# Degrees of a hypergraph layer as two rows of wide matmuls, with wider bias matmuls and matmuls on zeros

### What does this kernel compute?

```python
# layer 1 on each graph: x [512, 256], adj [512, 512]
Xw = x @ Wv + bv
e  = leaky_relu(sj[None, :] + si[:, None] + ab[0], 0.2)     # sj = Xw @ aw[:d], si = Xw @ aw[d:]
T  = adj * exp(e);  T /= T.sum(-1, keepdims=True) + 1e-12
H  = x @ Wk[0] + bk[0] + (T @ x) @ Wk[1] + bk[1] + (T @ T @ x) @ Wk[2] + bk[2]
x  = layernorm(x + relu(H))
# layer 2
Hn = (adj != 0);  w = adj[0, :]
Dn = 1 / (Hn @ w);  Be = 1 / Hn.sum(0)                      # 0 where the sum is 0
conv(v, W, b) = Dn * (Hn @ (Be * (Hn.T @ (v @ W.T)))) + b
h  = layer_norm(relu(conv(x, W1, b1))) * gamma + beta
out = layernorm(x + conv(h, W2, b2) + x)
```

### What does the change do?

The degrees are now made by four matmuls for each graph, with a 128-column window of a padded weight tile as stationary side and 512 columns of the transposed incidence matrix as moving side. They give rows in PSUM; ScalarE copies them to SBUF, and eight transposes turn them back into columns behind blocks 2 and 3 of hop two. Block 2 (no longer block 3) of hop two of graph 1 waits for the first step of VectorE on the degrees. The tiles of the hop biases have 128 rows instead of 64. The constant of the scores is made by two matmuls with two columns each, and VectorE adds `ab`, which is now loaded to all partitions; before, four matmuls and a fifth for `ab` made it. Six matmuls of 512 columns on zeros stand early in TensorE's order. VectorE's order in the stretch of hop two is changed.

```diff
--- before.py
+++ after.py
@@ -52,12 +52,12 @@
 
         vec = sb("vec", [3 * DB, P])
         vcols = sb("vcols", [P, 3 * DB])
-        ab_in, ones_row = sb("ab_in", [1, 1]), sb("ones_row", [1, P])
+        ab_in = sb("ab_in", [P, 1])
         score_const = sb("score_const", [P, 1])
 
         bk_in = sb("bk_in", [KS, D])
-        bk_split = sb("bk_split", [64, D], F32R)
-        bk_ones = sb("bk_ones", [64, P], F32R)
+        bk_split = sb("bk_split", [P, D], F32R)
+        bk_ones = sb("bk_ones", [P, P], F32R)
         b1_row, b2_row, bw_row = (sb(n, [P, w]) for n, w in (("b1_row", HID), ("b2_row", D), ("bw_row", D)))
         minus_half = sb("minus_half", [P, NB])
         table = sb("table", [P, 1])
@@ -72,9 +72,11 @@
         si_col, sj_col = sb2("si_col", [P, NB]), sb2("sj_col", [P, NB])
         si_row = sb2("si_row", [P, N])
         rowsum, rowinv = sb2("rowsum", [P, NB]), sb2("rowinv", [P, NB])
-        w_col = sb2("w_col", [P, NB, 2], F32R)
+        w_pad = sb2("w_pad", [P, P + 2 * NB], F32R)
+        w_col = [b[:, 0:2 * NB].rearrange("p (e s) -> p e s", s=2) for b in w_pad]
 
         deg, dn = sb("deg", [P, 3, NB, G]), sb("dn", [P, NB, G])
+        deg_rows = sb2("deg_rows", [P, N])
         be_count, be = sb2("be_count", [P, NB]), sb2("be", [P, NB])
         stats = [sb2(f"stats{n}_", [P, NB, 6]) for n in range(3)]
         mean_var = [sb2(f"mean_var{n}_", [P, NB, 2]) for n in range(3)]
@@ -128,9 +130,9 @@
         bank_y2, bank_xw = bank[0], bank[1]
         bank_vec = bank[0][2][:, 0:3 * DB]
         bank_score_w = bank[0][3][:, 0:DB * 2].rearrange("p (k s) -> p k s", s=2)
-        bank_const = bank[0][3][:, 300:301]
+        bank_const = bank[0][3][:, 300:302]
         bank_si = bank[0][3]
-        bank_deg = bank[1][3][:, 0:NB * G * 2].rearrange("p (r g s) -> p r g s", g=G, s=2)
+        bank_deg = banks[1][:, 2:4, :].rearrange("p g (r q) -> p r g q", q=P)[:, :, :, 0:2]
         bank_hid = [[b[2], b[3], b[0], b[1]] for b in bank]
         bank_w2, bank_bw = bank[1][2:4], bank_hid[0][0][:, D:2 * D]
 
@@ -168,6 +170,7 @@
         inc_done, inc_t_done, w_steps, be_steps = (
             sem2(n) for n in ("inc_done", "inc_t_done", "w_steps", "be_steps"))
         dn_steps = sem("dn_steps")
+        deg_rows_ps, deg_rows_done = sem("deg_rows_ps"), sem("deg_rows_done")
         m_hi_done, m_lo_done, ut_hi_done, ut_lo_done, z_done, h_done, ht_hi_done, ht_lo_done = (
             sem2(n) for n in ("m_hi_done", "m_lo_done", "ut_hi_done", "ut_lo_done", "z_done", "h_done",
                               "ht_hi_done", "ht_lo_done"))
@@ -204,7 +207,7 @@
             def small_loads():
                 sp.dma_start(vec[0:2 * DB, :], aw.rearrange("(q p) b -> q (p b)", p=P)).then_inc(vec_loaded, DMA)
                 sp.dma_start(vec[2 * DB:3 * DB, :], bv.rearrange("(q p) -> q p", p=P)).then_inc(vec_loaded, DMA)
-                sp.dma_start(ab_in[:, :], ab.rearrange("(a b) -> a b", b=1)).then_inc(vec_loaded, DMA)
+                sp.dma_start(ab_in[:, :], across(ab)).then_inc(vec_loaded, DMA)
                 sp.dma_start(bk_in[:, :], bk).then_inc(bk_loaded, DMA)
 
             def load_adjt(g):
@@ -283,6 +286,10 @@
                 for _ in range(n):
                     nc.tensor.transpose(bank[0][1][:, 0:P], ident[:, :], ident[:, :])
 
+            def fill(n):
+                for _ in range(n):
+                    nc.tensor.matmul(bank[0][1], zeros[:, 0:P], zeros[:, :], start=True, stop=True)
+
             def vector_columns():
                 pe.wait_ge(vec_loaded, 3 * DMA)
                 nc.tensor.transpose(bank_vec, vec[:, :], ident[0:3 * DB, 0:3 * DB]).then_inc(score_ps, 1)
@@ -318,13 +325,11 @@
 
             def score_columns():
                 pe.wait_ge(vcols_done, 1)
-                pe.wait_ge(constants_done, 2)
-                for q in range(2 * DB):
-                    nc.tensor.matmul(bank_const, vcols[:, 2 * DB + q % DB:2 * DB + q % DB + 1].to_broadcast([P, P]),
-                                     vcols[:, q:q + 1], start=(q == 0), stop=False)
-                nc.tensor.matmul(bank_const, ones_row[:, :], ab_in[:, :], start=False, stop=True)
+                halves = vcols[:, 0:2 * DB].rearrange("p (s a) -> p a s", a=DB)
+                for a in range(DB):
+                    nc.tensor.matmul(bank_const, vcols[:, 2 * DB + a:2 * DB + a + 1].to_broadcast([P, P]),
+                                     halves[:, a, :], start=(a == 0), stop=(a == DB - 1))
                 pe.wait_ge(wvt_loaded, DMA)
-                halves = vcols[:, 0:2 * DB].rearrange("p (s a) -> p a s", a=DB)
                 for k in range(DB):
                     last = product(bank_score_w[:, k, :], [(at(wvt_raw, a, k), halves[:, a, :]) for a in range(DB)])
                 last.then_inc(score_ps, 1)
@@ -390,7 +395,7 @@
             def hop_two(g, *blocks):
                 pe.wait_ge(v_done[g], V_FIRST + NB - 1)
                 for r in blocks:
-                    if g == 1 and r == NB - 1:
+                    if g == 1 and r == 2:
                         pe.wait_ge(dn_steps, 2)
                     for j in range(NB):
                         if r == 0:
@@ -401,14 +406,21 @@
                             start=(j == 0), stop=(j == NB - 1))
                     last.then_inc(hop2_ps[g], 1)
 
-            def degrees():
+            def degree_rows():
+                pe.wait_ge(ident_done, 4 + G)
                 pe.wait_ge(v_done[1], V_FIRST + NB - 1)
                 for g in range(G):
                     pe.wait_ge(inc_t_done[g], NB)
                     pe.wait_ge(w_steps[g], 2)
-                    for r in range(NB):
-                        last = product(bank_deg[:, r, g, :], [(at(inc_t[g], e, r), w_col[g][:, e, :])
-                                                              for e in range(NB)])
+                    for e in range(NB):
+                        last = product(bank[1][2 + g][:, :], [(w_pad[g][:, 2 * e:2 * e + P], inc_t[g][:, e, :])],
+                                       start=(e == 0), stop=(e == NB - 1))
+                    last.then_inc(deg_rows_ps, 1)
+
+            def degree_columns():
+                for g in range(G):
+                    pe.wait_ge(deg_rows_done, g + 1)
+                    last = transposes(bank[1][2 + g], [deg_rows[g][:, r * P:(r + 1) * P] for r in range(NB)])
                 last.then_inc(dn_steps, 1)
 
             def edges_of_x(g):
@@ -508,7 +520,9 @@
             zero_banks()
             project_first(0, 0, 1, 2, 3)
             project_first(1, 0, 1, 2, 3)
+            fill(3)
             vector_columns()
+            fill(3)
             add_hop_biases()
             project_first(2, 0, 1)
             score_columns()
@@ -522,8 +536,9 @@
             hop_one(0)
             hop_one(1)
             hop_two(0, 0, 1)
-            degrees()
+            degree_rows()
             hop_two(0, 2, 3)
+            degree_columns()
             hop_two(1, 0, 1, 2, 3)
             edges_of_x(0)
             edges_of_x(1)
@@ -608,6 +623,10 @@
                     act.wait_ge(wa_lo_done, 2)
                     act.wait_ge(wb_lo_done, 3)
                 copy(xw[1][:, r, :], bank_xw[r][:, :], xw_done[1])
+
+            def degree_row(g):
+                act.wait_ge(deg_rows_ps, g + 1)
+                copy(deg_rows[g][:, :], bank[1][2 + g][:, :], deg_rows_done)
 
             def score_row(g):
                 act.wait_ge(si_ps[g], 1)
@@ -749,6 +768,8 @@
             alpha_hi(1, 3)
             v_part_hi(0)
             v_part_hi(1)
+            degree_row(0)
+            degree_row(1)
             x1_part_hi(0, 0, 1, 2, 3)
             x1_part_hi(1, 0, 1, 2, 3)
             m_part_hi(0)
@@ -799,8 +820,7 @@
                 for g in range(G):
                     nc.vector.memset(f32(two_hi[g][:, :, D:D + 1]), 1.0)
                     nc.vector.memset(f32(two_hi[g][:, :, D + 1:DA]), 0.0)
-                nc.vector.memset(minus_half[:, :], -0.5)
-                nc.vector.memset(ones_row[:, :], 1.0).then_inc(constants_done, 1)
+                nc.vector.memset(minus_half[:, :], -0.5).then_inc(constants_done, 1)
 
             def vector_columns():
                 dve.wait_ge(score_ps, 1)
@@ -830,7 +850,9 @@
 
             def score_w_lo():
                 dve.wait_ge(wa_hi_done, 2)
-                nc.vector.tensor_copy(score_const[:, :], bank_const).then_inc(vcols_done, 1)
+                dve.wait_ge(vec_loaded, 3 * DMA)
+                nc.vector.tensor_scalar(score_const[:, :], bank_const[:, 0:1], bank_const[:, 1:2], ab_in[:, :],
+                                        ALU.add, ALU.add).then_inc(vcols_done, 1)
                 lo_of(wa_lo[:, :, D:DA], bank_score_w, wa_hi[:, :, D:DA], wa_lo_done)
 
             def xw_out(r):
@@ -1093,38 +1115,38 @@
             incidence(0, 1, 2)
             first_hop(1)
             second_hop(0, 0)
-            incidence(0, 3)
             residual(0, 0)
+            v_part_lo(1, 0, 1)
             second_hop(0, 1)
```

(28 more changed lines are left out.)

### What does the profiler show before the change?

How to read it: one execution, slowest core, us unless ns; L and a number is a source line. 1 busy time by engine, 2 the same in 40 slices (tenths; PEclk the granted TensorE clock), 3 DMA queues, 4 the chain that set the end, 5 groups by cost and what they waited for, 6 DMA issues and landing times.

```text
span 129.9 us, 2772 instructions; the slowest of 8 cores (127.4 to 129.9 us)
## 1 busy us (share of the span) xinstructions
PE 119.0 (92%) x789; PEld 108.5 (84%) x789; DVE 94.3 (73%) x263; ACT 59.3 (46%) x123; POOL 21.7 (17%) x31
## 2 busy tenths in 40 slices
PE   4999999997899799999999999999999999999900
PEld 4797896984898799999989877778899999999900
DVE  1337458059999989449998799497889952859962
ACT  2743223599996540002125676155636426450360
POOL 4000000000000000020221000000027859910340
PEclk9999779999999999559999999999999999999995
DMA  2999998000009864900000000000000000000044
GB/s 47 242 264 301 318 298 262 13 3 0 0 28 364 172 248 125 203 3 0 0 0 0 8 0 0 0 0 5 3 0 0 0 8 0 0 5 0 0 160 166
DMA packets 7282, 10.53 MB, mean 81 GB/s; under 512 B 475, under 2 KB 3940, under 8 KB 7268
## 3 DMA queue, kind: packets, MB, share of 16 engines
q1 hardware_dynamic: 6836, 9.84, 25.7%
q10 hardware_dynamic: 432, 0.52, 1.8%
HBM read 9.31 MB, written 1.05 MB: 80 GB/s over the span
## 4 chain that ended last, share of the span: by engine, by line
PE 65%; DVE 12%; issue 9%; DMA 4%; ACT 3%; POOL 1%; DVEq 1%; SPq 1%; POOLq 1%; ACTq 0%
PE banks L267 60%; DMA xw<-L_gnn_Wk 4%; PE banks L279 3%; DVE attn L864 2%; DVE big_lo L794 1%; DVE two_lo L794 1%; DVE stats L949 1%; POOL rstd L1260 1%; ACT attn L623 1%; DVE xw L939 1%; DVE xw L922 1%; SPq L201 1%; DVE inc_t L875 1%; ACT two_hi L563 1%; DVE mean_var L944 1%
## 5 line engine op out<-in xcount | busy, mean ns | idle before, releaser
L1260 POOL TENSOR_TENSOR rstd<-var,minus_half 128x2 f32<-128x2 f32 x12 | 8.5, 706 | 102.4 <-DVE var L953 102.4
L563 ACT ACTIVATE two_hi<-x 128x256 fp32r<-128x256 f32 x8 | 3.3, 419 | 18.2 <-DVE x L959 18.2
L267 PE MATMUL banks<-two_hi,big_hi 128*128 128x258 f32 x32 | 9.4, 294 | 1.9 <-ACT si_row L563 1.2
L267 PE MATMUL banks<-one_hi,big_hi 128*128 128x256 f32 x32 | 10.5, 328 | 0.0
L267 PE MATMUL banks<-one_lo,big_hi 128*128 128x256 f32 x32 | 10.3, 320 | 0.0
L267 PE MATMUL banks<-one_hi,big_lo 128*128 128x256 f32 x32 | 10.2, 320 | 0.0
L267 PE MATMUL banks<-w_hi,big_hi 128*128 128x256 f32 x32 | 9.5, 296 | 0.0
L563 ACT ACTIVATE one_hi<-xw 128x256 fp32r<-128x256 f32 x16 | 6.0, 411 | 6.8 <-DVE xw L1008 3.5
L267 PE MATMUL banks<-two_hi,big_lo 128*128 128x258 f32 x32 | 9.1, 283 | 0.0
L267 PE MATMUL banks<-w_lo,big_hi 128*128 128x256 f32 x32 | 9.1, 283 | 0.0
L267 PE MATMUL banks<-w_hi,big_lo 128*128 128x256 f32 x32 | 9.0, 283 | 0.0
(11 more groups left out here) (146 smaller groups left out, 389.4 us busy)
## 6 DMA issues: line engine op xcount, KB each, us to landing
adj_in<-adjt SPq DMA_DIRECT2D x4, 512.0 KB, 9.3
adj_in<-adj SPq DMA_DIRECT2D x2, 1024.0 KB, 6.1
x_in<-x SPq DMA_DIRECT2D x2, 512.0 KB, 13.2
out<-xw SPq DMA_DIRECT2D x4, 256.0 KB, 2.4
xw<-L_gnn_Wk SPq DMA_DIRECT2D x4, 128.0 KB, 4.2
attn<-xt SPq DMA_DIRECT2D x2, 256.0 KB, 5.9
attn<-L_gnn_W SPq DMA_DIRECT2D x1, 512.0 KB, 8.2
adj_in<-L_gnn_W SPq DMA_DIRECT2D x1, 512.0 KB, 3.9
```

Of the source, the lines that this page charges most:

```text
L267: last = nc.tensor.matmul(to, left, right, start=(start and t == 0), stop=(stop and t == len(terms) - 1))
L563: nc.scalar.activation(dst, src, ACT.Copy, scale=scale).then_inc(signal, 1)
L1260: nc.gpsimd.tensor_tensor(rstd[n][g][:, b], var[n][g][:, b], minus_half[:, b], ALU.pow).then_inc(rstd_done[n][g], 1)
```

### How fast was the old version?

| | us |
|---|---|
| median of 2 runs | 133.53 (132.99 to 134.07) |
| profiled execution, its own time | 131.46 |
| its span (slowest core; all cores 127.4 to 129.9) | 129.9 |
| busy: PE, DVE, ACT, POOL | 119.0, 94.3, 59.3, 21.7 |
| mean granted TensorE clock, core 4 (all cores 0.950 to 0.969) | 0.950 |

### What did the forecast say?

The prediction took TensorE to bound the kernel where the change acts. Its terms, -3.4 - 0.7 - 0.3 + 1.3 = -3.1 us, gave 130.4 us, range 127.9 to 133.0.

### Faster or slower?

Faster: a run takes 3.4% less time than it did.

The kernel after takes 129.33 us (median of 11 executions, 128.0 to 132.78) against 134.05 us before (10 executions, 132.56 to 134.3): ratio 0.966, 95% interval 0.960 to 0.971. It is 3.4% faster, that is 4.6 us (134.05 x 0.0343; the medians are 4.7 us apart). The profiled execution of after took 129.15 us, with a span of 127.6 us on its slowest core. The ratio and the times measured in the experiments leave out executions over 1.5% above the fastest of their kernel or with one half of the chip over 1% longer at a lower clock (some had two cores at a mean clock near 0.81), while counts of executions by their clocks, and the seven of the kernel before beside the first four experiments, take in all.

The account below looks back on a forecast made before the run.

Parts of the forecast that it names:

- the narrow degrees lower the clock, and that wide ones don't: Behind the degrees in hop two: clock 0.50 after 32 two-column matmuls, expected gone if 512-column matmuls keep the array filled.
- this low clock is worth 3.4 us: Behind the degrees on TensorE: 6.9 us of half speed are 3.4 us of work, counted as -3.4 us.
- the degrees cost 3.2 us instead of 3.9: TensorE's degrees: eight 512-column matmuls at 0.28 us and eight transposes at 0.12 us, counted as -0.7 us.
- the early part is worth 0.3 us: Early TensorE: zeros add 1.7 us, shorter score constant saves about 0.7, early low clock up to 1.7; taken as -0.3 us.
- VectorE takes back 1.3 us: Before the second layer: VectorE has the same work in less time, so TensorE waits for it; charged +1.3 us.
- the middle ones: Terms for the degrees' low clock (-3.4 us), the degrees' own time (-0.7 us) and VectorE (+1.3 us).
- the start, 133.53 us: Time of the kernel before from which the forecast's summed change of -3.1 us was counted.

Follow-up runs that it names:

- the first four experiments: Kernel after with early part put back (133.48, 134.8 us); kernel before with early part alone (130.42 us); kernel after with narrow degrees spread (128.52 us) or in one block (132.05 us).

### Why was the prediction right on the time and wrong on where it comes from?

The main cause of the 4.6 us is TensorE's low clock (1.2 instead of 2.4 GHz), in two places, and the early one is the larger. With the early part of the change alone (matmuls on zeros, hop biases on 128 rows, short score constant) the kernel took 130.42 us instead of 134.05; the degrees part on top of it brings it to 129.33 us. With the degrees part alone it took 133.5 and 134.8 us.

**That the narrow degrees lower the clock, and that wide ones don't.** Right. Before, all eight cores fell to 0.50 within 4.5 us from the start of the 32 two-column matmuls, while TensorE issued without a gap; after, none did. The Trainium skill ("TensorE: Matmul & The Clock Gate", Part 1) knows two clock states of the array, 1.2 and 2.4 GHz, set by how busy it was; the stretches at 0.50 and 1.00 agree. The same page ("Why this matters for your kernels") warns of idle gaps between matmuls as the cause of drops in mid-kernel; here the clock fell with no gap at all, so in this kernel gaps are not the only way to it.

**That this low clock is worth 3.4 us.** Sized from a core with a long fall. In the trace of before the low clock lasted about 6.8 us on three cores and about 3.4 us on the other five. From VectorE's first step on hop one to its first step on the second layer (the edge count of graph 0) the three took 30.8 to 31.1 us, the five 29.6 to 29.7; after, all took 28.4 to 28.9. So up to there the change gives about 2.4 us on a core with the long fall, a little under the 2.8 us that the prediction has for the degrees part (3.4 + 0.7 - 1.3), and about 1.1 us on the others. A pair of kernels shows that not all of this is the clock. With narrow matmuls in one block the kernel took 132.05 us, with the same ones spread between wide ones 128.52; of these 3.5 us about 1.2 are waits for VectorE that also stand on the two cores whose clock didn't fall.

**That the degrees cost 3.2 us instead of 3.9.** Nearly right: 2.7 us (1.93 for eight matmuls of 512 columns at 0.24 us each, 0.79 for eight transposes at 0.10).

**That the early part is worth 0.3 us.** This is the step that failed. It was summed from one core of one execution: 1.7 us of matmuls on zeros against 0.7 and a low clock worth up to 1.7. Measured by itself the early part is worth 3.6 us. What the time follows is the slowest of eight cores. Of seven executions of the kernel before on one chip, six had at least one core with a mean clock of 0.931 to 0.934 and took 133.7 to 134.5 us; on a second chip it was six of seven again (0.924 to 0.933). The one on the first chip in which no core was below 0.957 took 131.4 us, only 1.0 us more than with the early part, and the profiled execution that the prediction read was like that one (131.46 us, lowest clock 0.950). The work is the same: spans of 132.6 us at 0.932 and of 129.3 us at 0.959 are, as an estimate, both about 124 us at full clock. With the early part alone no core was below 0.956 in four executions. With the whole change one execution of twelve still had a core at 0.951, so the early part makes the long fall rare, not impossible. A trace of the kernel without the early part shows such a core: half speed for about 10 us from 12 to 23 us, and the first hop done 5 us late, at 43.5 instead of 38.2 us. A trace of the kernel after with the hop biases on 64 rows shows another, at 43.8 us. That it is the same in the slow cores of the kernel before is inferred from their mean clocks, since no trace of one was taken. In the page before, the early low clock showed as 77 in PEclk, on four of eight cores, and TensorE had the chain there. Which piece of the early part does it is shown in part: with the score constant made by the longer run of narrow matmuls the low clock came back for about 3.4 us on three of eight cores; what the zeros and the 128 rows do by themselves stays open.

**That VectorE takes back 1.3 us.** Right in kind, too small. TensorE waits 1.8 us for VectorE at the head of the second layer on every core of after, where it waited 0.2 to 0.5 us. Behind this wait two of eight cores fell to 0.50, and VectorE's edge count of graph 1 starts 32.5 us behind its first step on hop one there, 31.0 to 31.5 us on the other six. One low core is enough: in ten of twelve executions of after the lowest mean clock is 0.974 to 0.979, near the 0.977 of the two cores with the fall in the trace, whose other cores have 0.984 to 0.990. So on top of the early part the degrees part brought 1.1 us of the 2.8 us that the prediction gave to it. With the narrow matmuls spread out, and at most 0.7 us of this wait, no core had such a fall, and the kernel took 128.52 us. That the wait causes the fall was not tried by itself, and it doesn't always follow: in five traces with the wait of 1.6 us on all eight cores, two cores fell in three of them and none in two.

That the sum came out at 130.4 us for 129.33 is luck: the early term was 3.3 us too small, the middle ones together 1.7 us too large, and the start, 133.53 us, stood 0.5 us under the median of 134.05.

### What carries over to other kernels?

Where the slowest of several cores is the time, compare the span and mean clock of every core over several executions before pricing a low clock: a fall that is short on the profiled core can be long on one core in most executions. Runs of narrow matmuls cost more than their own time: the clock can fall behind them, and the engine that reads TensorE's results gets nothing to do meanwhile. Spreading them between wide ones is as good as making them wide (128.52 us against 129.33), and here it was simpler. When TensorE gets its clock back, look at which engine it runs into next, since a new wait there can bring a new fall.

### What did the runs show of the hardware that was not expected?

- A run of 32 two-column matmuls, issued without a gap, brought half clock on all eight cores in two traces (for 3 to 7 us, beginning 2 to 5 us from the start of the run) and on six of eight in a third; the same 32 in groups of four behind six 256-column matmuls on none.
- The low clock differs from core to core in the same execution of the same program: in one trace it lasted early about 10 us on one core, about 3.4 us on three and was absent on four.
- A core can fall to half clock behind a single wait of 1.6 us with matmuls of 256 columns on both sides: two of eight cores did in the kernel after, the other six had the same wait and stayed at 1.00.
- A load of one number to all 128 partitions took 7.0 us to land at the time of the big loads, and held up TensorE by 1.6 us on one core.
